# Interleaving the chunks of the q and k projections in a four-layer graph kernel

### What is the reference?

```python
x = _layernorm(x + edge_max(x, adj, L0_b))            # layer 0
x = _layernorm(x + graph_attention(x, W, a, beta, adj))  # layer 1: scores s1[i] + s2[j]
x = _layernorm(x + (adj @ x) @ weight + bias)         # layer 2
# layer 3
q = (x @ Wq + bq).reshape(b, n, H, HD)
k = (x @ Wk + bk).reshape(b, n, H, HD)
v = (x @ Wv + bv).reshape(b, n, H, HD)
scores = jnp.einsum('bihd,bjhd->bhij', q, k) / jnp.sqrt(jnp.float32(HD))
weights = softmax(scores + mask)
x = _layernorm(x + jnp.einsum('bhij,bjhd->bihd', weights, v))
```

### What does the change do?

The first chunks of q and k are projected one behind the other, then the transpose that forms the second scores of layer 1, then the second chunks of q and k. `projection` now does one chunk. The semaphores are raised by the second chunks, as before.

```diff
-            def projection(banks, w, slot):
+            def projection(banks, w, slot, c):
...
-                for c, bank in enumerate(banks):
-                    chunk = slot.part(L_QK) * CHUNKS + c
-                    cols = slice(chunk * P, (chunk + 1) * P)
-                    if c == 1:
-                        slot.wait(pe, score_exp, L_QK, 1)
-                    for k in range(KC):
...
+                bank, chunk = banks[c], slot.part(L_QK) * CHUNKS + c
+                cols = slice(chunk * P, (chunk + 1) * P)
+                if c == 1:
+                    slot.wait(pe, score_exp, L_QK, 1)
+                for k in range(KC):
...
                     slot.wait_last(pe, (edge_max_done, L_EDGE, 1), (q_done, L_QK, 1))
-                    projection(q_bank, "wq", slot).then_inc(q_mm, 1)
+                    projection(q_bank, "wq", slot, 0)
+
+                    slot.wait_last(pe, (y2_lo_done, L_GCN, 1), (k_done, L_QK, 1))
+                    projection(k_bank, "wk", slot, 0)
                 if slot.on(L_ATT):
...
                       .then_inc(s2_mm, 1)
                 if slot.on(L_QK):
 
-                    slot.wait_last(pe, (y2_lo_done, L_GCN, 1), (k_done, L_QK, 1))
-                    projection(k_bank, "wk", slot).then_inc(k_mm, 1)
+                    projection(q_bank, "wq", slot, 1).then_inc(q_mm, 1)
+                    projection(k_bank, "wk", slot, 1).then_inc(k_mm, 1)
```

More of the change, by code:

```diff
@@ L953, in _ @@
             y2 = [a[:, :].rearrange("p (k n) -> p k n", k=KC) for a in (y2_hi, y2_lo)]
-            def projection(banks, w, slot):
+            def projection(banks, w, slot, c):
                 w_hi, w_lo = weights[w]
                 first = slot.buf(L_QK, BUFS) // GROUP * GROUP
-                for c, bank in enumerate(banks):
-                    chunk = slot.part(L_QK) * CHUNKS + c
-                    cols = slice(chunk * P, (chunk + 1) * P)
-                    if c == 1:
-                        slot.wait(pe, score_exp, L_QK, 1)
-                    for k in range(KC):
[L965 to L970, removed]
+                bank, chunk = banks[c], slot.part(L_QK) * CHUNKS + c
[3 more added lines that the diff above has]
+                for k in range(KC):
+                    pe.matmul(bank[:, 0:2 * PAIR], w_hi[:, k, cols],
+                              xt[:, k, :, first:first + GROUP, :].rearrange("p t g n -> p t (g n)"),
+                              start=k == 0, stop=False)
+                    ins = pe.matmul(bank[:, 0:PAIR], w_lo[:, k, cols],
+                                    xt_hi[:, k, first:first + GROUP, :].rearrange("p g n -> p (g n)"),
+                                    start=False, stop=k == KC - 1)
                 return ins
```

### What does the profiler show before the change?

The page is one execution under the profiler, slowest core; times in us unless marked ns, Lnnn a source line. Parts: engine busy times, 40 slices in busy tenths (PEclk is TensorE's granted clock), DMA queues, the critical chain, the costliest instruction groups (busy, mean ns, idle before and its releaser), DMA issues. The chain is left out here.

```text
span 2511.9 us, 55083 instructions
## 1 busy us (share of the span) xinstructions
PE 2434.1 (97%) x15509; PEld 2072.2 (82%) x15509; DVE 2208.4 (88%) x6939; ACT 1333.6 (53%) x4104; POOL 1454.0 (58%) x1801
## 2 busy tenths in 40 slices
PE   3899999999999999999999999999999999999995
PEld 2788888888888888888888888888888888888884
DVE  5889889889889989999999999999999999999974
ACT  3455555555555555555555555555555555555543
POOL 2555566566566566566566566565565665665641
PEclk9999999999999999999999999999999999999997
DMA  4256666666666666666666666566666666666564
GB/s 131 64 131 138 140 139 139 141 139 140 140 139 140 139 139 140 139 139 142 138 138 142 138 138 142 138 138 142 138 140 140 139 141 138 141 139 139 126 139 101
DMA packets 1375069, 341.01 MB, mean 136 GB/s; under 512 B 1078576, under 2 KB 1339312, under 8 KB 1375024
## 3 DMA queue, kind: packets, MB, share of 16 engines
q1 hardware_dynamic: 1375024, 340.47, 59.5%
HBM read 173.35 MB, written 166.99 MB: 135 GB/s over the span
## 5 line engine op out<-in xcount | busy, mean ns | idle before, releaser
L929 PE MATMUL rot<-w_hi,y_hi 128*128 128x512 f32 x1024 | 415.5, 406 | 3.0 <-DVE y_lo L843 2.3
L931 PE MATMUL rot<-w_hi,y_lo 128*128 128x512 f32 x1024 | 403.6, 394 | 0.0
L930 PE MATMUL rot<-w_lo,y_hi 128*128 128x512 f32 x1024 | 402.0, 393 | 0.0
L506 ACT ACTIVATE probs<-score,sc_nmax 128x128 f32<-128x128 f32 x1024 | 362.1, 370 | 26.0 <-DVE sc_nmax L678 22.9
L380 POOL TENSOR_TENSOR ve<-mv,eps_col 128x1 f32<-128x1 f32 (+1 forms) x448 | 130.1, 291 | 350.9 <-DVE mv L663 256.4
L413 POOL TENSOR_TENSOR x2b<-x,bias 128x512 f32<-128x512 f32 x128 | 165.9, 1296 | 272.9 <-DVE x L782 272.9
L423 POOL TENSOR_SCALAR e<-e 128x512 f32<-128x512 f32 x128 | 246.9, 1929 | 24.0 <-ACT e L566 24.0
L678 DVE CUSTOM_DVE_ANT_0 score<-score,mask 128x128 f32<-128x128 f32 x1024 | 259.4, 315 | 1.3 <-PE score L1028 1.3
L388 POOL TENSOR_TENSOR rs<-ve,half_neg 128x1 f32<-128x1 f32 (+1 forms) x448 | 250.3, 572 | 0.6
L700 DVE CUSTOM_DVE_ANT_0 dot_tmp<-x,u 128x512 bf16<-128x512 f32 x256 | 234.3, 951 | 18.3 <-ACT x L615 13.7
L408 POOL TENSOR_TENSOR x<-x,o_norm 128x512 f32<-128x512 f32 x128 | 165.6, 1294 | 141.4 <-DVE o_norm L736 141.4
(11 more groups left out here) (129 smaller groups left out, 7036.5 us busy)
## 6 DMA issues: line engine op xcount, KB each, us to landing
pt_hbm<-probs SPq DMA_DIRECT2D x508, 128.0 KB, 2.8
probs_t<-pt_hbm SPq DMA_DIRECT2D x127, 512.0 KB, 4.0
x_in<-in_x SPq DMA_DIRECT2D x128, 256.0 KB, 4.0
xt_hbm<-x_b SPq DMA_DIRECT2D x512, 64.0 KB, 2.1
xt_f<-xt_hbm SPq DMA_DIRECT2D x128, 256.0 KB, 2.8
out_x<-x SPq DMA_DIRECT2D x128, 256.0 KB, 2.5
ot_hbm<-o_t SPq DMA_DIRECT2D x508, 64.0 KB, 1.9
o_norm<-ot_hbm SPq DMA_DIRECT2D x127, 256.0 KB, 2.7
```

Of the source, the lines that this page charges most:

```text
L506: ins = act.activation(probs[:, 0, c, t, :], score_tile(c, g, h), ACT.Exp, bias=sc_nmax[:, c, t:t + 1], scale=-1.0, accum_out=sc_sum[:, pa ...
L929: pe.matmul(outp, lh, rh, start=first, stop=False)
L930: pe.matmul(outp, lh, rl, start=False, stop=False)
L931: return pe.matmul(outp, ll, rh, start=False, stop=last)
```

### How long did it take before?

| | |
|---|---|
| median of 3 runs | 2515.13 us (2514.23 to 2516.68) |
| profiled execution | 2513.85 us, span 2511.9 us |
| TensorE matmuls, busy | 2434.1 us, 97% of the span |
| VectorE busy | 2208.4 us, 88% |
| ScalarE busy | 1333.6 us, 53% |
| GpSimd busy | 1454.0 us, 58% |
| granted TensorE clock | 0.989 |
| one slot, from L985 at 1206.34 us to L985 at 1225.13 us | 18.79 us |
| TensorE at L1016 waiting for k's join, whole run | 1.9 us, once |
| VectorE waiting for ScalarE's q before q's join, 1200 to 1940 us | 16.8 us, 19 times |

### Did it help?

Change in run time: +0.71%.

| | before | after |
|---|---|---|
| median | 2514.95 us, 4 runs (2514.23 to 2516.68) | 2532.93 us, 4 runs (2532.32 to 2534.55) |
| ratio | 1 | 1.0071, 95% interval 1.0054 to 1.0089 |
| span of the profiled execution | 2511.9 us | 2531.0 us |
| mean slot in the middle of the run (300 to 2250 us) | 18.793 us | 18.929 us |

The time rose by 18.0 us. The last row is worked out from the trace: the mean distance of the transposes for the second scores, one in each slot. A slot became 0.136 us longer, and 128 slots of that make 17.4 us.

What follows compares the result with a forecast made beforehand. The prediction took TensorE, 97% busy, to bound the kernel; 0.22 us more in some 125 slots is 28 us, and 2515 + 28 gives 2543 us, range 2519 to 2566 us.

Steps and rivals of the forecast that it cites:

- TensorE fills the slot and has no idle time to give back: Middle of the run: TensorE, 97% busy, sets the pace; its matmuls fill a slot of 18.79 us.
- q's join begins 1.13 us later: VectorE: q's join would begin at about 1212.58 us instead of 1211.45, as q's second chunk ends at 1211.67.
- the slack of 0.9 us ahead of the aggregation: Line 1016: aggregation matmuls start at 1215.64 us, k's join ends at 1214.72; later joins would use up this margin.
- the rest of VectorE's lag: VectorE's delay beyond what makes TensorE stand; its later idle time was to absorb it.
- the mean wait of TensorE per slot: Ahead of the aggregation matmuls of line 1016: 0.22 us in some 125 slots, 28 us in all.
- one kind of slot: Two neighbouring slots: VectorE needs 3.27 us from q's join to k's end in one, 3.02 us in the other.
- The long wait: TensorE's stand for k's join ahead of the aggregation in one of two kinds of slot, about 0.35 us.
- The short wait: TensorE's stand for k's join ahead of the aggregation in the other kind of slot, 0.1 us.
- the hand-off and the weight load: Between k's join and the aggregation matmuls: a hand-off and an exposed weight load, estimated at 0.15 us together.
- The strongest way to the other side: VectorE's operations close up, k's join lands before 1215.6 us, time stays at 2516 us; chance of within 0.2%: 0.23.

### Why was the prediction right in direction and mechanism, and too high in size?

**The main cause.** The change finishes q's projection one chunk later, so VectorE joins q 1.13 us later and, working in order, k 0.8 to 1.0 us later; the aggregation matmuls of layer 2, which overwrite k's bank, then wait for k's join, and TensorE loses 0.09 us in three slots of four and 0.27 us in the fourth. Nothing of this is in the matmuls: with their old order and only the semaphore for q raised a chunk later, the kernel took 2534.35 us against 2532.93 us with the change and 2515 to 2516 us before it. And with the change left whole but the aggregation writing another bank, it took 2519.1 us, with a slot of 18.793 us as before the change, though the joins were as late as with the change.

**What held of the forecast.**
- That TensorE fills the slot and has no idle time to give back: the stretches of a slot ahead of the wait (5.41 us) and behind it (12.18 us) are the same before and after, and all of the 0.136 us per slot stayed.
- That q's join begins 1.13 us later: it moved from 1.44 to 2.57 us behind the transpose for the second scores in three slots of four (to 2.65 us in the fourth). The forecast's terms, the end of the third chunk at 1211.67 us and 0.87 us, add up to 1212.54 and not to its 1212.58 us; the missing 0.04 us is what passes between q's last matmul and ScalarE's start (1220.00 to 1220.04 after the change).
- That the slack of 0.9 us ahead of the aggregation is used up. Counted to the moment at which the aggregation's weights are loaded, it was 0.7 us: k's join, which ended 4.72 us behind that transpose, now ends 5.50 us behind it in three slots of four and 5.74 us in the fourth. TensorE issues the last matmul before the aggregation at 5.41 us, and in the kernel before it loaded the aggregation's weights at that moment.
- That the rest of VectorE's lag costs nothing: no other wait of TensorE appeared in the middle of the run.

**The step that failed** is the mean wait of TensorE per slot. It was put at 0.22 us, the mean of 0.35 us in one kind of slot and 0.1 us in the other, as if there were equally many of both. It measured 0.136 us. Two errors are in it:
- The kinds of slot were told apart by the wrong sign. The forecast compared two neighbouring slots, one with the statistics of the output and one without, and took the difference for theirs. The forecast also took a turn of the loop for one slot, but its body holds four, and the difference belongs to the first of them: there the normalization for layer 3 (x3) starts 0.28 us after VectorE's reciprocal starts, in the other three 0.12 us, and after the change ScalarE's first copy of q starts 1.78 us behind the transpose for the second scores, in the other three 1.70 us. Of 103 slots in the middle of the run, 25 wait 0.27 us, not half of them. With one in four the forecast's own figures give (0.35 + 3 x 0.1) / 4 = 0.16 us a slot, 20 us and 2535 us.
- The long wait was put at 0.35 us and measured 0.27 us. In that slot q's join moved by 1.21 us (1.44 to 2.65), but VectorE's operations closed up by 0.18 us: the last one ahead of k's join started 0.24 us before it, and now 0.06 us. So k's join ended 1.02 us later (4.72 to 5.74), not 1.13 us. The time of a group from first start to last end includes such gaps, even where the row shows no idle time.

The short wait came out right, 0.1 us against 0.09 us, but by luck, as two misses cancel. k's join ended 0.1 us earlier there than forecast: the same gap closed from 0.40 to 0.06 us, and only 0.25 us of it had been counted as idle. And what follows the end of k's join, the hand-off and the weight load that is no longer hidden, was estimated at 0.15 us; it cost 0.22 us in these slots (1.20 us from the end of the join to the score matmuls, while the kernel before took 0.98 us from the start of the aggregation to the scores). In the fourth slot it cost 0.16 us.

The strongest way to the other side that the forecast named was that VectorE's operations close up and k's join lands in time. They did close up, by 0.34 us in three slots of four and 0.18 us in the fourth, which was too little: k's join still ended 0.10 us and 0.33 us after the moment at which TensorE had loaded the aggregation's weights before the change.

### What carries over to other kernels?

A semaphore raised behind the last of several pieces reports the whole late. When pieces are interleaved, ask when each consumer's input is complete, and not only in what order the producer works: here two chunks swapped places at no cost on TensorE, and the whole price was paid through another engine's fixed order.

An engine that waits a little more and is not the bottleneck can still end a bottleneck's slack. Count that slack where the bank is used again, and check which slots share it: compare the four slots of a loop body, not two neighbours.

Here it was better to take the wait away where it starts, with another bank (2519.1 us). Moving the normalization for layer 3 behind k's join, so that the late engine joins k earlier, removed the wait as well, but made the load of the attention weights, which had been in time, late: every second slot took 0.13 us more, and that kernel took 2526.21 us.

### What did the runs show of the hardware?

- A wait for a join that ends 0.10 us after the moment at which TensorE had loaded the next weights before costs 0.09 us, although the profile puts 0.24 us of idle time at the weight load and names no releaser for it (79 of 105 slots). Where the join ends 0.33 us after that moment, the wait costs 0.27 us, and the profile names VectorE's join (26 slots). That the first kind too is the wait for k's join was shown by taking that wait away: both lines are gone with the aggregation in a bank of its own.
- In the first slot of each loop turn VectorE leaves 0.16 us more between the reciprocal and the next operation (0.28 against 0.12 us from start to start), in the kernels before and after. In the first five slots with that reciprocal, which stand ahead of the loop, the distance is 0.12 us. What the engine does there stays open.
- VectorE's normalization of 128x512 values takes 0.545 us by itself. Moved behind k's join, where GpSimd's addition has begun ahead of it, it takes 0.68 us in three slots of four and 0.85 us in the fourth. In all 103 slots of the middle of that run it ends 0.28 or 0.29 us after GpSimd's operation does (1220.41 behind 1220.12 in one of them), although it starts 0.90 us after that operation in the three and 0.73 us in the fourth. By the Trainium skill (SBUF — State Buffer, section "Who interferes with whom") the two engines share a pair of ports; of a VectorE operation in a mode that uses both its ports and a GpSimd operation, whichever starts first holds the pair for its whole length while the other is blocked. The trace agrees in that the end hangs on GpSimd's end and not on the operation's own start; in which mode VectorE ran is not shown.
